# A kernel with eight attention experts: query and key projections as three float32r products, and a new order of jobs

## The chip, the cores and the metric

The program runs on one core of one Trainium2 chip. The metric is device time in microseconds (us) of one execution; three runs of the kernel before took 2319.66 to 2321.2 us, median 2320.51 us.

## The reference, cut to what matters

The input x has 4 sequences of 512 tokens with 256 features, float32. Four blocks follow one another, each added to x: cross attention to a short context, a layer of eight attention experts, a second cross attention, and a feed-forward layer with weights of plus and minus one. The change touches the second block, whose experts are self attention with 16 heads of 16 features:

```
def expert_step(acc, params):
    qw, qb_, kw, kb_, vw, vb_, ow, ob_, g = params
    q = (x @ qw.T + qb_).reshape(B, S, H, Dh).transpose(0, 2, 1, 3)
    k = (x @ kw.T + kb_).reshape(B, S, H, Dh).transpose(0, 2, 1, 3)
    v = (x @ vw.T + vb_).reshape(B, S, H, Dh).transpose(0, 2, 1, 3)
    scores = jnp.einsum('bhqd,bhkd->bhqk', q, k) * scale
    p = jax.nn.softmax(scores, axis=-1)
    o = jnp.einsum('bhqk,bhkd->bhqd', p, v)
    o = o.transpose(0, 2, 1, 3).reshape(B, S, E) @ ow.T + ob_
    return (acc + o * g[..., None], None)
```

A router picks two experts for each token and gives the gates g (zero for the experts not picked). Here x is normalised and has B = 4, S = 512, E = 256, H = 16, Dh = 16.

## The kernel before, in words

The stage `expert_stage` computes all eight experts for all four sequences: 32 pairs of an expert and a sequence, numbered m. One pair is cut into jobs:

- `project` (line 1114), four jobs a = 0 to 3 (a half c of the features for queries or keys w): 4 matmuls in float32, 128x256 each, of a weight block in `wqk` with the transposed normalised input `t.xnT`. ScalarE evacuates the result with its bias into `raw` (`project_taken`, line 1191). GpSimd (POOL) splits `raw` into a float32r high part (`project_high`, line 1351) and the rest (`split_low`, line 1358), and 12 DMAs on the SyncE queue (`move_split`, line 934) spread both over the partitions of `qs` and `ks`.
- `maxima` (line 1066), 32 steps of two matmuls on two halves of the array's rows: scores, whose row maxima VectorE takes (line 1226). They go back through `row_max` (line 1102) and a DMA into two extra rows of `qs`.
- `attend` (line 1078), 32 steps of two matmuls: the transposed scores less the maximum, exponentiated by ScalarE (line 1182).
- `values` (line 1094), 16 jobs of 4 matmuls; `project_v` (line 1126) and `add` (line 1141), two jobs each of 4 matmuls in float32, in pieces of one matmul. `evacuate`, `move_out`, `invert`, `keep`, `spread` and `norm` divide by the sums of the softmax and bring the heads back together.

PSUM has eight banks. Three pairs of banks go round among the steps of `maxima` and `attend` (`SLOTS`); bank 6 (`OUT`) is for `values`; bank 7 (`SH`) is shared by `row_max`, `project`, `project_v` and `add`, and each of these waits (`shared`) until the one before has been evacuated.

The order is written out by hand in the table `PLAN`, a list of (job, how many pairs ahead, arguments). It is run through once per round n = -3, -2, ...; every engine takes from it the jobs that it has a part in, in this order, and waits on semaphores for the rest. So the number of pairs ahead only means something among the jobs of one engine. Ahead of certain steps of the first pair the router's jobs are put in (`ROUTE_BEFORE`), and its work on ScalarE and VectorE with them.

## Time and profile before

| | us |
|---|---|
| runs of the kernel, median (lowest to highest) | 2320.51 (2319.66 to 2321.2) |
| the profiled execution, its own time | 2321.51 |
| its span in the trace | 2319.7 |
| busy within the span: TensorE matmuls | 2187.0 |
| VectorE | 1618.1 |
| ScalarE | 1437.2 |
| GpSimd | 496.6 |

The profile comes from one execution, whose own time is 1.8 us over its span and 1.0 us over the median. The expert stage lies between 176 us and about 2002 us of the span. A busy TensorE in these tables means that some matmul is under way; matmuls overlap in the records, so the starts of successive records, not their durations, say what a job costs.

### The profile page before, as it was taken

The numbers are of one execution on the slowest core, as the hardware profiler recorded it, in microseconds if no ns is written. First come the engines' busy times: TensorE is split into PE (matmuls) and PEld (weight loads), VectorE is DVE, ScalarE is ACT, GpSimd is POOL, SyncE is SP. The second block draws the span as 40 slices with busy tenths as digits, with TensorE's granted clock in tenths as the row PEclk, the third lists the DMA queues.
The fourth block names the chain that finished last, engine by engine and source line by source line (L and its number), as shares of the span: only waits on it lengthen the run. The fifth ranks groups of instructions, "written<-read, shape, count | busy, mean of one in ns | idle before, by whom it ended". The sixth has DMA issues, their size and how long they took to land. (4 is left out here: it accounts for less than half of the span.)

```text
span 2319.7 us, 33463 instructions
## 1 busy us (share of the span) xinstructions
PE 2187.0 (94%) x12756; PEld 1162.6 (50%) x12756; DVE 1618.1 (70%) x2078; ACT 1437.2 (62%) x1770; POOL 496.6 (21%) x448
## 2 busy tenths in 40 slices
PE   6987899999999999999999999999999999387999
PEld 3675444444444444444444444444444433266887
DVE  6654677777777777777777777777777774475432
ACT  2432167777777777777777777777777768245542
POOL 2413102222222222222222222222223220022000
PEclk9987699999999999999999999999999999697999
DMA  2002013222222222232222222222322220100000
GB/s 71 1 19 86 28 55 108 78 77 90 91 88 88 94 78 80 93 102 80 76 85 94 92 87 94 78 77 92 105 81 76 81 78 26 67 1 1 10 10 19
DMA packets 99680, 158.65 MB, mean 68 GB/s; under 512 B 27448, under 2 KB 27840, under 8 KB 99136
## 3 DMA queue, kind: packets, MB, share of 16 engines
q1 hardware_dynamic: 99520, 156.50, 19.7%
q8 instruction: 102, 1.67, 0.3%
q14 instruction: 58, 0.48, 0.1%
HBM read 32.70 MB, written 3.15 MB: 15 GB/s over the span
## 5 line engine op out<-in xcount | busy, mean ns | idle before, releaser
L1226 DVE TENSOR_REDUCE experts_nmx<-ps 128x2 f32<-128x1024 f32 x1024 | 1229.1, 1223 | 377.2 <-PE ps L1066 377.0
L1182 ACT ACTIVATE experts_prob<-ps 128x1024 f32<-128x1024 f32 x1024 | 1019.5, 1024 | 361.5 <-PE ps L1078 358.1
L1094 PE MATMUL ps<-experts_prob,experts_vs 128*32 128x512 f32 x4096 | 542.9, 608 | 2.0 <-ACT experts_out_sb L1215 1.0
L1066 PE MATMUL ps<-experts_ks,experts_qs 48*128 48x512 f32 x2048 | 449.4, 446 | 8.4 <-DVE experts_nmx L1226 6.3
L1078 PE MATMUL ps<-experts_qs,experts_ks 50*128 50x512 f32 x2048 | 444.9, 441 | 9.5 <-DVE experts_nmx L1226 4.4
L1078 PEld LDWEIGHTS ps<-experts_qs,experts_ks 50*128 50x128 f32 x2048 | 192.8, 185 | 291.0 <-issue 169.1
L1066 PEld LDWEIGHTS ps<-experts_ks,experts_qs 48*128 48x128 f32 x2048 | 196.0, 189 | 273.2 <-issue 124.4
L1114 PE MATMUL ps<-main_xnT,expert_weights_wqk 128*128 128x256 f32 x1024 | 271.0, 404 | 8.0 <-ACT experts_raw L1191 6.9
L1358 POOL TENSOR_TENSOR experts_parts<-experts_raw,experts_parts 128x512 fp32r<-128x512 f32 x128 | 163.6, 1280 | 513.2 <-PE ps L1078 513.2
L1114 PEld LDWEIGHTS ps<-main_xnT,expert_weights_wqk 128*128 128x128 f32 x1024 | 185.9, 194 | 82.9 <-issue 43.6
L1366 POOL TENSOR_TENSOR experts_nd<-experts_nd 128x512 f32<-128x512 f32 x64 | 81.9, 1280 | 550.1 <-DMA experts_nd<-kept 547.7
L1094 PEld LDWEIGHTS ps<-experts_prob,experts_vs 128*32 128x32 f32 x4096 | 84.3, 108 | 188.1 <-issue 173.6
L1141 PE MATMUL ps<-expert_weights_wo,experts_onT 128*128 128x256 f32 x512 | 139.5, 406 | 14.2 <-POOL experts_onT L1373 13.2
L1351 POOL CAST experts_parts<-experts_raw 128x512 fp32r<-128x512 f32 x128 | 74.8, 612 | 319.1 <-DMA experts_ks<-experts_parts 274.8
L1126 PE MATMUL ps<-expert_weights_wv,main_xnT 128*128 128x256 f32 x512 | 140.8, 409 | 0.8 <-ACT experts_raw L1191 0.8
L1191 ACT ACTIVATE experts_raw<-ps,expert_weights_wqk 128x512 f32<-128x512 f32 x128 | 87.6, 684 | 86.9 <-PE ps L1114 81.0
L1456 PE MATMUL ps<-sign_hp,main_w 128*128 128x512 f32 x512 | 123.6, 395 | 0.0
L1126 PEld LDWEIGHTS ps<-expert_weights_wv,main_xnT 128*128 128x128 f32 x512 | 92.0, 195 | 59.8 <-issue 49.4
L1141 PEld LDWEIGHTS ps<-expert_weights_wo,experts_onT 128*128 128x128 f32 x512 | 91.6, 194 | 58.5 <-issue 47.7
L1591 DVE TENSOR_TENSOR sign_hp<-main_xnT,sign_hp 128x512 fp32r<-128x512 f32 x64 | 44.3, 692 | 97.7 <-ACT sign_hp L1552 97.7
L1456 PEld LDWEIGHTS ps<-sign_hp,main_w 128*128 128x128 f32 x512 | 96.1, 188 | 21.5
L1373 POOL TENSOR_SCALAR experts_onT<-experts_nd,expert_weights_vb 128x512 f32<-128x512 f32 x64 | 100.1, 1564 | 9.5 <-POOL experts_nd L1366 4.3
(179 smaller groups left out, 1501.7 us busy)
## 6 DMA issues: line engine op xcount, KB each, us to landing
experts_qs<-experts_parts SPq DMA_DIRECT2D x384, 128.0 KB, 2.8
experts_ks<-experts_parts SPq DMA_DIRECT2D x384, 128.0 KB, 2.8
experts_nd<-experts_out_sb SPq DMA_DIRECT2D x128, 128.0 KB
experts_nd<-kept SPq DMA_DIRECT2D x128, 128.0 KB
expert_weights_wqk<-in_e_qk SPq DMA_DIRECT2D x8, 514.0 KB, 4.2
experts_qs<-experts_nm SPq DMA_DIRECT2D x256, 8.0 KB
main_x<-in_x SPq DMA_DIRECT2D x4, 512.0 KB, 6.5
expert_weights_wv<-in_e_v SPq DMA_DIRECT2D x8, 256.0 KB, 4.1
```

The source lines that it names most:

```text
L1066: last = nc.tensor.matmul(pair_of("maxima", m, a)[:, j, :], qs[m % 2][rows, slot, q * P:(q + 1) * P], ks[m % 2][rows, slot, :], start=True ...
L1078: last = nc.tensor.matmul(pair_of("attend", m, a)[:, j, :], ks[m % 2][rows, 2 * g + p, k * P:(k + 1) * P], qs[m % 2][rows, 2 * g + p, :], ...
L1094: last = nc.tensor.matmul(OUT[32 * j:32 * (j + 1), :], vs[m % 2][:, k, G4 * g + j, :, :].rearrange("p d a -> p (d a)"), prob[:, k, j, :], ...
L1114: last = nc.tensor.matmul(SH[:, half * n:(half + 1) * n], wqk[:, col:col + P], t.xnT[:, kc, tok:tok + n], start=kc == 0, stop=kc == KC - 1)
L1126: last = nc.tensor.matmul(SH[:, tile * D:(tile + 1) * D], t.xnT[:, kc, tok:tok + P], wv[m // B % 2][:, kc * D:(kc + 1) * D], start=kc == 0 ...
L1141: last = nc.tensor.matmul(SH[:, tile * D:(tile + 1) * D], onT[:, kc, q * P:(q + 1) * P], wo[m // B % 2][:, kc * D:(kc + 1) * D], start=kc ...
L1182: nc.scalar.activation(prob[:, k, 2 * p:2 * p + 2, :], pair_of("attend", m, a), ACT.Exp, scale=DH ** -0.5)\
L1191: nc.scalar.activation(raw[:, a % 2, :], SH, ACT.Identity, bias=bias).then_inc(raw_ready, 1)
L1226: nc.vector.tensor_reduce(nmx[:, q, :, slot], pair_of("maxima", m, a), AX.X, ALU.max, negate=True)\
L1358: nc.gpsimd.tensor_tensor(parts[:, a % 2, 1, :], raw[:, a % 2, :], parts[:, a % 2, 0, :].bitcast(F32), ALU.subtract)\
L1373: nc.gpsimd.tensor_scalar(onT[:, c, :], nd[c][:, 0, :], vb[:, m // B, c:c + 1], None, ALU.add).then_inc(normed, 1)
L1456: last = nc.tensor.matmul(target, w[:, k, c * P:(c + 1) * P], src[:, part, k, :], start=k == 0 and part == 0, stop=k == n - 1 and part == 1)
```

## The change

Three things are changed.

1. GpSimd splits the projections' operands into float32r parts: once per pair the 128x1024 input of that sequence (`split_x`, into `xh` and `xl`), once per expert the 128x1024 weights (`split_weights`, into `wqk_high` and `wqk_low`). Each split is a copy (high) and a subtraction (low).
2. A `project` job is now three products, high by high, high weights by low input, low weights by high input, each of two matmuls of 128x512 in float32r: 6 matmuls of 512 columns in place of 4 float32 matmuls of 256 columns. Its first job of a pair waits for `x_split`, and at a new expert for `w_split`, in place of the load of the weights.
3. `PLAN` is another table.

```
+            def split_x(r, m, _):
+                if m >= 1:
+                    r.wait(misc_made, misc_count, m - 1, "project", 3)
+                x = t.xnT[:, :, (m % B) * S:(m % B + 1) * S]
+                nc.gpsimd.tensor_copy(xh[:], x).then_inc(x_high, 1)
+                r.wait(x_high, lambda m: m + 1, m)
+                nc.gpsimd.tensor_tensor(xl[:], x, xh[:].bitcast(F32), ALU.subtract).then_inc(x_split, 1)
+
+            def split_weights(e):
+                pool.wait_ge(wqk_in, 16 * (e + 1))
+                w = wqk[:, 0:4 * KC * P]
+                nc.gpsimd.tensor_copy(wqk_high[:], w).then_inc(w_high, 1)
+                pool.wait_ge(w_high, e + 1)
+                nc.gpsimd.tensor_tensor(wqk_low[:], w, wqk_high[:].bitcast(F32), ALU.subtract).then_inc(w_split, 1)
+
+            def split_w(r, m, _):
+                if m % B == B - 1 and m < PAIRS - 1:
+                    split_weights(m // B + 1)
...
             def project(r, m, a, i):
-                (c, w), (half, kc) = divmod(a, 2), divmod(i, 2)
+                c, w = divmod(a, 2)
                 if i == 0:
                     shared(r, "project", m, a)
-                    if m % B == 0 and a == 0:
-                        r.wait(wqk_in, lambda m: 16 * (m // B + 1), m)
-                col = ((w * KC + c) * KC + kc) * P
-                tok, n = (m % B) * S + half * S // 2, S // 2
-                last = nc.tensor.matmul(SH[:, half * n:(half + 1) * n], wqk[:, col:col + P], t.xnT[:, kc, tok:tok + n],
-                                        start=kc == 0, stop=kc == KC - 1)
-                if i == PIECES - 1:
+                    if a == 0:
+                        r.wait(x_split, lambda m: m + 1, m)
+                        if m % B == 0:
+                            r.wait(w_split, lambda m: m // B + 1, m)
+                weights, x = ((wqk_high, xh), (wqk_high, xl), (wqk_low, xh))[i]
+                for kc in range(KC):
+                    col = ((w * KC + c) * KC + kc) * P
+                    last = nc.tensor.matmul(SH, weights[:, col:col + P], x[:, kc, :], start=i == 0 and kc == 0,
+                                            stop=i == 2 and kc == KC - 1)
+                if i == PIECES["project"] - 1:
                     last.then_inc(misc_made, 1)
...
             for i in range(2):
                 nc.gpsimd.memset(ks[i][:].bitcast(F32), 1.0).then_inc(k_ones, 1)
-            Rounds(pool, {"project_high": project_high, "split_low": split_low, "norm": norm})
+            split_weights(0)
+            Rounds(pool, {"split_x": split_x, "split_w": split_w, "project_high": project_high, "split_low": split_low, "norm": norm})
```

Of the table, two lines of before and two of the change:

```
-    ("maxima", 1, 28), ("move_split", 1, 0), ("attend", 0, 29), ("load_qk", 1, 0), ("project", 3, 1, 0),
-    ("project", 3, 1, 1), ("project", 3, 1, 2), ("project", 3, 1, 3), ("split_low", 0, 2), ("attend", 0, 30),
+    ("maxima", 2, 7), ("attend", 1, 2), ("project", 3, 1, 0), ("project", 3, 1, 1), ("project", 3, 1, 2),
+    ("load_qk", 1, 0), ("split_low", -1, 0),
```

In the new table the jobs of one round on TensorE are cut into 87 runs of one kind where the old one has 88; `project` lies in four runs (before five, one job being in two pieces), `project_v` in four (before three), the other kinds as before or within one.

TensorE in the middle of the stage. First before (`maxima` is L1066, `attend` L1078, `values` L1094, `project` L1114):

```order
L1078 MATMUL ps<-experts_qs,experts_ks 128x512 x2
L1066 MATMUL ps<-experts_ks,experts_qs 128x512 x4
L1114 MATMUL ps<-main_xnT,expert_weights_wqk 128x256 x4
L1066 MATMUL ps<-experts_ks,experts_qs 128x512 x2
L1078 MATMUL ps<-experts_qs,experts_ks 128x512 x2
L1066 MATMUL ps<-experts_ks,experts_qs 128x512 x2
L1114 MATMUL ps<-main_xnT,expert_weights_wqk 128x256 x2
```

Then in the change (`maxima` is L1067, `attend` L1079, `values` L1095, `project` L1118):

```order
L1079 MATMUL ps<-experts_qs,experts_ks 128x512 x2
L1118 MATMUL ps<-experts_xh,expert_weights_wqk_high 128x512 x2
L1118 MATMUL ps<-experts_xl,expert_weights_wqk_high 128x512 x2
L1118 MATMUL ps<-experts_xh,expert_weights_wqk_low 128x512 x2
L1067 MATMUL ps<-experts_ks,experts_qs 128x512 x2
L1079 MATMUL ps<-experts_qs,experts_ks 128x512 x2
L1067 MATMUL ps<-experts_ks,experts_qs 128x512 x2
L1095 MATMUL ps<-experts_prob,experts_vs 32x512 x4
L1103 MATMUL ps<-main_const,experts_nms 16x128 x4
```

A job of four matmuls has become one of six, in one piece, between the same kinds of steps.

GpSimd at the start of the expert stage, before:

```order
L1376 MEMSET experts_ks 128x4096 x2
L1351 CAST experts_parts<-experts_raw 128x512 x2
L1358 TENSOR_TENSOR experts_parts<-experts_raw,experts_parts 128x512 x2
L1351 CAST experts_parts<-experts_raw 128x512 x2
L1358 TENSOR_TENSOR experts_parts<-experts_raw,experts_parts 128x512 x2
```

and in the change (with its waits):

```order
L1401 MEMSET experts_ks 128x4096 x2
L1361 CAST expert_weights_wqk_high<-expert_weights_wqk 128x1024 [waits expert_weights_wqk_in]
L1363 TENSOR_TENSOR expert_weights_wqk_low<-expert_weights_wqk,expert_weights_wqk_high 128x1024 [waits experts_w_high]
L1353 CAST experts_xh<-main_xnT 128x1024
L1355 TENSOR_TENSOR experts_xl<-main_xnT,experts_xh 128x1024 [waits experts_x_high]
L1376 CAST experts_parts<-experts_raw 128x512 [waits experts_raw_ready]
```

Both splits come behind the two memsets and ahead of everything that the first projection feeds.

TensorE around the last `maxima` of the last pair, before:

```order
L1066 MATMUL ps<-experts_ks,experts_qs 128x512 x2
L1078 MATMUL ps<-experts_qs,experts_ks 128x512 x2
L1094 MATMUL ps<-experts_prob,experts_vs 32x512 x4
L1078 MATMUL ps<-experts_qs,experts_ks 128x512 x4
L1102 MATMUL ps<-main_const,experts_nms 16x128 x4
```

and in the change:

```order
L1067 MATMUL ps<-experts_ks,experts_qs 128x512 x2
L1079 MATMUL ps<-experts_qs,experts_ks 128x512 x2
L1145 MATMUL ps<-expert_weights_wo,experts_onT 128x256
L1095 MATMUL ps<-experts_prob,experts_vs 32x512 x4
L1079 MATMUL ps<-experts_qs,experts_ks 128x512 x4
L1145 MATMUL ps<-expert_weights_wo,experts_onT 128x256 x4
```

Behind the last `maxima` the order has 30 steps of `attend` before and 40 in the change; ahead of the first `attend` it has 30 steps of `maxima` and 10 jobs of `project` before, 38 and 9 in the change.

## Rows read from the trace of the kernel before

**Rows 1.** The page: TensorE's busy time, and and its clock in 40 slices.

```profile
PE 2187.0 (94%) x12756; PEld 1162.6 (50%) x12756; DVE 1618.1 (70%) x2078; ACT 1437.2 (62%) x1770; POOL 496.6 (21%) x448
...
PEclk9987699999999999999999999999999999697999
```

**Rows 2.** Windows (busy us per engine, clock, DMA share, GB/s): the stage, one pair.

```profile
320.00:1900.00 1580.00, 1574.47 (x9726) 732.34 (x9722) 1228.45 (x1246) 1138.71 (x1308) 383.26 (x354) 1.00 0.26 87
...
902.70:956.00 53.30, 53.23 (x332) 24.81 (x328) 41.45 (x43) 38.38 (x46) 12.99 (x12) 1.00 0.24 83
```

**Rows 3.** The page: costliest groups of instructions.

```profile
L1226 DVE TENSOR_REDUCE experts_nmx<-ps 128x2 f32<-128x1024 f32 x1024 | 1229.1, 1223 | 377.2 <-PE ps L1066 377.0
L1182 ACT ACTIVATE experts_prob<-ps 128x1024 f32<-128x1024 f32 x1024 | 1019.5, 1024 | 361.5 <-PE ps L1078 358.1
```

**Rows 4.** Timeline of TensorE (start, duration): the projections of one round.

```profile
916.51 1.99 PE L1114 MATMUL ps<-main_xnT,expert_weights_wqk 128*128 128x256 f32 x8
918.43 0.50 PE L1078 MATMUL ps<-experts_qs,experts_ks 50*128 50x512 f32 x2
...
948.28 1.13 PE L1114 MATMUL ps<-main_xnT,expert_weights_wqk 128*128 128x256 f32 x4
949.34 0.50 PE L1078 MATMUL ps<-experts_qs,experts_ks 50*128 50x512 f32 x2
```

**Rows 5.** Timeline of TensorE in the last stage: float32r matmuls of 512 columns.

```profile
2199.64 2.03 PE L1456 MATMUL ps<-sign_hp,main_w 128*128 128x512 f32 x8
2201.50 1.10 PE L1456 MATMUL ps<-sign_xp,main_w 128*128 128x512 f32 x4
```

**Rows 6.** Groups of weight loads: the projections' (page), the last stage's (2180 to 2310).

```profile
L1114 PEld LDWEIGHTS ps<-main_xnT,expert_weights_wqk 128*128 128x128 f32 x1024 | 185.9, 194 | 82.9 <-issue 43.6
...
L1456 PEld LDWEIGHTS ps<-sign_hp,main_w 128*128 128x128 f32 x384 | 72.2, 189 | 16.3
```

**Rows 7.** Timeline: TensorE's first projection, first `maxima`, first `attend`.

```profile
176.23 1.97 PE L1114 MATMUL ps<-main_xnT,expert_weights_wqk 128*128 128x256 f32 x8 [1.02 <-PEq L260]
...
180.80 7.31 PE L1009 MATMUL ps<-experts_prob,main_xnT 128*128 128x128 f32 x64
...
218.85 1.22 PE L1066 MATMUL ps<-experts_ks,experts_qs 48*128 48x512 f32 x4
...
281.79 0.41 PE L1078 MATMUL ps<-experts_qs,experts_ks 50*128 50x512 f32 x2
```

**Rows 8.** Timeline of TensorE: behind the last `maxima`, and the last `values`.

```profile
1939.82 0.40 PE L1078 MATMUL ps<-experts_qs,experts_ks 50*128 50x512 f32 x2
...
1975.59 1.99 PE L1141 MATMUL ps<-expert_weights_wo,experts_onT 128*128 128x256 f32 x8
```

**Rows 9.** Timelines of GpSimd and ScalarE at the start of the stage.

```profile
176.19 6.96 POOL L1376 MEMSET experts_ks<- 128x4096 f32 x2 [46.44 <-POOLq L260]
...
203.81 0.69 ACT L1191 ACTIVATE experts_raw<-ps,expert_weights_wqk 128x512 f32<-128x512 f32 x1 [3.87 <-PE ps L1114]
204.39 0.85 ACT L1157 ACTIVATE main_std<-main_mv,main_const 128x4 f32<-128x4 f32 x4
```

**Rows 10.** The page: GpSimd's copy and subtraction, and the load of the weights.

```profile
L1358 POOL TENSOR_TENSOR experts_parts<-experts_raw,experts_parts 128x512 fp32r<-128x512 f32 x128 | 163.6, 1280 | 513.2 <-PE ps L1078 513.2
...
L1351 POOL CAST experts_parts<-experts_raw 128x512 fp32r<-128x512 f32 x128 | 74.8, 612 | 319.1 <-DMA experts_ks<-experts_parts 274.8
...
expert_weights_wqk<-in_e_qk SPq DMA_DIRECT2D x8, 514.0 KB, 4.2
```

**Rows 11.** Timeline of GpSimd within one pair.

```profile
940.58 1.26 POOL L1366 TENSOR_TENSOR experts_nd<-experts_nd 128x512 f32<-128x512 f32 x1 [15.25 <-DMA experts_nd<-kept]
...
943.53 1.17 POOL L1351 CAST experts_parts<-experts_raw 128x512 fp32r<-128x512 f32 x2
```

**Rows 12.** Timelines of TensorE and VectorE: one step of `maxima` and its reduction.

```profile
901.51 0.40 PE L1066 MATMUL ps<-experts_ks,experts_qs 48*128 48x512 f32 x2
...
901.95 1.23 DVE L1226 TENSOR_REDUCE experts_nmx<-ps 128x2 f32<-128x1024 f32 x1 [0.44 <-PE ps L1066]
```

More of the change, by code:

```diff
@@ new lines @@
+    ("maxima", 2, 5), ("move_max", 0, 0), ("project", 3, 0, 0), ("project", 3, 0, 1), ("project", 3, 0, 2),
+    ("attend", 1, 0),
+    ("maxima", 2, 6), ("values", 0, 14), ("project_taken", 3, 0), ("attend", 1, 1),
+    ("maxima", 2, 7), ("attend", 1, 2), ("project", 3, 1, 0), ("project", 3, 1, 1), ("project", 3, 1, 2),
+    ("load_qk", 1, 0), ("split_low", -1, 0),
+    ("maxima", 2, 8), ("project_high", -1, 1), ("project_taken", 3, 1), ("attend", 1, 3), ("move_out", -1, 2),
+    ("norm", -4, 0), ("evacuate", 0, 3),
@@ new lines @@
+    ("maxima", 2, 9), ("values", 0, 15), ("row_max", 1, 1),
+    ("maxima", 2, 10), ("attend", 1, 4), ("split_low", -1, 1), ("norm", -4, 1), ("project_high", -1, 2),
+    ("maxima", 2, 11), ("max_taken", 1, 1), ("values", 1, 0), ("move_split", 1, 1), ("attend", 1, 5),
+    ("maxima", 2, 12), ("values", 1, 1), ("attend", 1, 6),
+    ("maxima", 2, 13), ("values", 1, 2), ("attend", 1, 7),
+    ("maxima", 2, 14), ("attend", 1, 8), ("invert", 0, 1), ("move_out", -1, 3), ("project", 3, 2, 0),
+    ("project", 3, 2, 1), ("project", 3, 2, 2),
@@ new lines @@
+    ("maxima", 2, 21), ("values", 1, 5), ("attend", 1, 14), ("split_low", -1, 2),
+    ("maxima", 2, 22), ("values", 1, 6), ("attend", 1, 15), ("max_taken", 2, 0),
+    ("maxima", 2, 23), ("split_x", 0, 0), ("attend", 1, 16), ("row_max", 2, 0),
+    ("maxima", 2, 24), ("move_out", 0, 0),
+    ("maxima", 2, 25), ("values", 1, 7), ("spread", -1, 1), ("attend", 1, 17), ("project_taken", 3, 3),
+    ("maxima", 2, 26), ("project", 3, 3, 0), ("project", 3, 3, 1), ("project", 3, 3, 2),
+    ("maxima", 2, 27), ("attend", 1, 18), ("attend", 1, 19), ("project_v", 2, 1, 0), ("project_v", 2, 1, 1),
@@ new lines @@
+    ("maxima", 2, 28), ("split_w", -1, 0), ("evacuate", 1, 1), ("project_v", 2, 1, 2), ("project_high", -1, 3),
+    ("project_v", 2, 1, 3),
+    ("maxima", 2, 29), ("values_taken", 2, 1), ("attend", 1, 20), ("move_split", 2, 0), ("split_low", -1, 3),
+    ("values", 1, 8), ("attend", 1, 21),
+    ("maxima", 2, 30), ("attend", 1, 22), ("add", 0, 0, 0), ("add", 0, 0, 1), ("add", 0, 0, 2), ("attend", 1, 23),
+    ("maxima", 2, 31), ("added_up", 0, 0), ("attend", 1, 24), ("add", 0, 0, 3), ("values", 1, 9),
@@ L743 @@
+    ("maxima", 3, 0), ("invert", 1, 0), ("attend", 1, 25), ("max_split", 2, 1), ("attend", 1, 26), ("add", 0, 1, 0),
+    ("add", 0, 1, 1), ("add", 0, 1, 2), ("add", 0, 1, 3), ("attend", 1, 27),
+    ("maxima", 3, 1), ("attend", 1, 28), ("project_high", 0, 0), ("values", 1, 10), ("evacuate", 1, 2),
+    ("maxima", 3, 2), ("values", 1, 11), ("attend", 1, 29), ("attend", 1, 30), ("added_up", 0, 1),
+    ("maxima", 3, 3), ("values", 1, 12), ("values", 1, 13), ("move_out", 0, 1),
 )
```

79 lines of the change are left out of this document (25 added, 54 removed).

## The prediction

> **What bounds the kernel now.** I read the page first. TensorE is busy for 94% of the span and its clock is at the full level in nearly all slices, with dips before and after the expert stage [rows 1]. The windows then give the stage and one pair in it: in the 53.3 us from 902.7 on, TensorE is busy for 53.23, VectorE for 41.45, ScalarE for 38.38 and POOL for 12.99, at a clock of 1.00, its 2.4 GHz level [rows 2]. The two large groups of VectorE and ScalarE, the row maxima (1223 ns each) and the exponentials (1024 ns each), stand idle before their work for hundreds of us, released by TensorE [rows 3]. So the stage runs at the pace of TensorE's queue, and an instruction taken out of it shortens every pair, until another chain becomes the longest.
>
> The pace as the orders need it: the first attend starts at 281.79 [rows 7]; behind the last maxima, at 1939.82, 30 attend steps are left, which with their values jobs end at about 1975.6 [rows 8]. That is 994 steps in 1658 us, 1.668 us each (53.4 us for a pair of 32), and then 30 steps in 35.8 us, 1.19 each. In that last part VectorE's steps are gone and ScalarE is nearly the bound.
>
> **Projections, the main term.** From the starts in the timeline, a whole float32 job of 8 records occupies TensorE for 918.43 - 916.51 = 1.92 us, and half a job (4 records) for 949.34 - 948.28 = 1.06 [rows 4]. Four records more cost 0.86, so a record costs 0.215 and each run has some 0.20 fixed, for changing to and from the other kinds of step. A pair has three whole jobs and one in two halves: 3 x 1.92 + 2 x 1.06 = 7.88 us. The new matmul, float32r, 512 columns, all 128 rows, is in no job of this stage, but in the last stage: 8 records from 2199.64 to 2201.50, 0.232 each [rows 5]. Six are 1.39 us. The fixed part lies between nothing (0.232 is already above the cost of a float32 record) and the 0.20 of the float32 run; I take the middle, 0.10. A job is then 1.49 us (1.39 to 1.59), a pair 5.96, and **1.92 us a pair are saved** (bounds 1.50 and 2.31). Step length: 1.668 - 1.92 / 32 = 1.608 us.
>
> Weight loads: the rows show 189 ns for a load in the last stage and 194 ns for one of the projections [rows 6], so float32r weights load no faster. The Trainium skill ("TensorE: Matmul & The Clock Gate", section on Fast Weight Load and DoubleRow) says that fast loads are on when there are 128 weights and the type isn't FP32. If float32r counted as such a type, loads would be shorter than the float32 ones; the trace disagrees, and the sum by the page would only go to the low bound of the job.
>
> **The other jobs of the new order.** Runs per round go from 88 to 87: one fewer for project, one more for project_v, the rest as before. One run is worth some 0.1 to 0.2 us, so I take no change (plus or minus 0.3 us a pair). The long jobs stay single between steps, so VectorE and ScalarE are fed about as evenly as before.
>
> **POOL.** A copy of 512 columns takes 612 ns, a subtraction 1280 [rows 10]; at 1024 columns I take twice that, 1.22 + 2.56 = 3.78 us, once per pair and once per expert: 32 x 3.78 + 8 x 3.78 = 151 us more POOL work. In a pair it goes from 13.0 to 16.8 of 51.4 us, so it costs nothing as long as it isn't late. What is late next: the split of the next pair's input waits for the fourth projection, and TensorE wants it at the next pair's first. In the new table these stand at maxima 26 and behind maxima 5: 11 steps, some 17 us, for 3.8 us of work. At a new expert the load of the weights (4.2 us to landing [rows 10]), their split (3.8) and the evacuation (0.7) come on top: 12.5 us. It fits, with 4 us to spare, seven times; project_high and split_low of the fourth job wait behind these on POOL, and with them 12 DMAs of move_split and, behind those on the SyncE queue, a move_out. Their maxima are 22 steps, 35 us, away. POOL's queue also has norm ahead, which waits 15.25 us for its DMA [rows 11]; that wait ends before project_high of the third job, and I see 5 us or more of slack. All this at nothing; if the slack is less, it is the rival below.
>
> **Start of the stage.** Before, the first projection starts at 176.23 [rows 7]. Now it stands behind POOL's memsets (176.19 + 6.96 [rows 9]) and two splits: 183.15 + 2 x 3.78 = 190.7, 14.5 us later. But the first maxima, at 218.85, hang on the router, whose chain goes through ScalarE's root at 204.39, right behind the evacuation of the sixth projection at 203.81 [rows 9]. The new order has only four projections ahead of it: two from 190.7 to 195 with their evacuations, the router's 64 matmuls, 7.2 us from 180.80 on [rows 7], to 202, two more to 206.5. So only **+2 us** are left of the 14.5. Then 38 steps of maxima instead of 30 lie ahead of the first attend. The eight more are VectorE's, 1.22 us each: **+10**. The first attend comes at 294 (bounds 286 and 304, since the clock is at its low level for part of it and shorter projections give some back).
>
> **End of the stage.** 40 steps instead of 30 behind the last maxima, at 1.19 each: 47.6 instead of 35.8, **+12**. Behind that the chain of the last add is the same.
>
> **The sum.** Between lie 1024 - 40 = 984 steps x 1.608 = 1582 us instead of 1658: **-76**. In all -76 + 12 + 12 = **-52 us**. The profiled execution took 2321.5 us, 1.0 over the median of 2320.5; 2321.5 - 52 = 2269.5, **2270 us**. Unknown costs alone: the job's bounds give 2258 to 2283, the start -8 to +10.
>
> **Rivals.**
>
> *More of it* (0.18): switches cost nothing beyond 0.232 a matmul, and the longer lead of maxima over attend takes away waits in the middle. 2.3 us a pair, 31 pairs: 2258, less if the start gives back its 8: 2250. For it: some of TensorE's switches to a step are longer than others, which a better order may cure. Against it: in the rows TensorE is without a gap already.
>
> *Less of it* (0.23): shorter projections leave less cover for the wait on the three bank pairs. Then a switch costs the full 0.20, and several steps wait 0.1 us. 1.3 us a pair: 2270 + 31 x 0.6 = 2289. For it: the waits are already near. A step of maxima holds its banks from 901.51 to 903.18, 1.67 us [rows 12], while three steps with nothing between them take TensorE 1 us.
>
> *No gain* (0.04): the pace is not TensorE's but that of the banks or of VectorE, and the time stays at 2316 to 2325. Against it: three bank pairs at 1.67 us serve 64 steps in 64 x 1.67 / 3 = 36 us, VectorE needs 41 us, and a pair takes 53.3.
>
> *Slower* (0.05): the split comes too late. POOL works in order, and its new jobs stand behind norm's wait for DMAs [rows 11] or are held by the fourth projection; TensorE then stands before the first projection of each pair, with every later maxima behind it. It costs L in each of 31 pairs against the 52 us of the sum, so it turns slower from L = 52 / 31 = 1.7 us on. At L = 3 the time is 2270 + 31 x 3 = 2363. Against it: the 17 us of slack above.
>
> **How the numbers follow.** The forecast, 2260 to 2280, has 0.50, more of it 0.18, less of it 0.23, no gain 0.04, slower 0.05. The range reaches from 2250 to 2292: it takes in the larger and the smaller gain and leaves out no gain, slower and the far ends of the others, under 2 in 10. A measurement of this kernel can tell about 0.2% (5 us) from no change. Faster by more: 0.50 + 0.18 + 0.23 and a little of no gain, 0.92; within 0.2%, 0.03; slower 0.05.
>
> **What would show it.** Right: project's 6 records 1.4 to 1.6 us from start to the next step's start; a pair of about 51.4 us with TensorE still busy throughout; first attend near 294; 46 to 49 us from the last maxima to the last values; POOL near 16.8 us a pair with no TensorE wait on its splits. Wrong: a pair of 53 us with idle TensorE ahead of L1118, released by POOL; matmuls of L1118 at over 0.25 us; VectorE's or ScalarE's releases ahead of L1067 and L1079 grown to more than 1 us a pair; or a first attend later than 304.

## The result and the profile after

The changed kernel takes 2300.26 us, the median of four runs (2292.95 to 2305.01), beside 2320.09 (2318.89 to 2321.2) for the kernel before: a ratio of 0.9912, with a 95% interval of 0.9884 to 0.994. It is faster, but by 20 us and not by the 50 forecast, and the time lies 8 us above the top of the range, 2292. The profiled execution took 2292.95 us, with a span of 2291.2, so 28.5 us less than the span of before.

The page, the engines' busy time and TensorE's clock, to be held against [rows 1]:

```profile
PE 2132.5 (93%) x12500; PEld 1107.1 (48%) x12500; DVE 1627.3 (71%) x2078; ACT 1448.6 (63%) x1770; POOL 635.5 (28%) x528
...
PEclk9986699999999999999999999999999999697999
```

Two windows, the stage and one pair in it (busy us of TensorE, its weight loads, VectorE, ScalarE, POOL, then the clock), which answer to [rows 2]:

```profile
320.00:1900.00 1580.00, 1571.95 (x9682) 701.25 (x9684) 1261.49 (x1283) 1173.64 (x1334) 512.32 (x429) 1.00 0.26 88
902.70:954.75 52.05, 51.95 (x324) 23.25 (x320) 41.16 (x43) 38.68 (x45) 16.46 (x14) 1.00 0.25 84
```

A pair takes 52.05 us in place of 53.3, and TensorE is still without a gap. POOL has 3.5 us more work a pair, and within the stage TensorE doesn't wait for it. It does so once, ahead of the very first projection, in the groups of the page:

```profile
L1118 PE MATMUL ps<-experts_xh,expert_weights_wqk_high 128*128 128x512 f32 x256 | 96.7, 460 | 16.4 <-POOL experts_xl L1355 14.8
```

The timeline of TensorE in mid-stage (start, duration) shows one job of the new kind, to be held against [rows 4]:

```profile
918.05 0.72 PE L1118 MATMUL ps<-experts_xh,expert_weights_wqk_high 128*128 128x512 f32 x2
918.61 0.63 PE L1118 MATMUL ps<-experts_xl,expert_weights_wqk_high 128*128 128x512 f32 x2
919.08 0.62 PE L1118 MATMUL ps<-experts_xh,expert_weights_wqk_low 128*128 128x512 f32 x2
919.63 0.50 PE L1079 MATMUL ps<-experts_qs,experts_ks 50*128 50x512 f32 x2
```

From start to the next step's start it is 919.63 - 918.05 = 1.58 us. By the starts, the middle product takes 0.47, the first 0.56 and the last 0.55: the extra sits at both edges of the run.

The milestones of TensorE's timeline, which answer to [rows 7, 8]: the first `maxima`, the first `attend`, the last `maxima` and the last `attend`.

```profile
228.31 1.22 PE L1067 MATMUL ps<-experts_ks,experts_qs 48*128 48x512 f32 x4
...
296.09 0.67 PE L1079 MATMUL ps<-experts_qs,experts_ks 50*128 50x512 f32 x2
...
1893.89 0.40 PE L1067 MATMUL ps<-experts_ks,experts_qs 48*128 48x512 f32 x2
...
1944.85 0.50 PE L1079 MATMUL ps<-experts_qs,experts_ks 50*128 50x512 f32 x2
```

With these the difference falls into three parts. The kernel before has its last `maxima` just ahead of [rows 8]:

```profile
1939.57 0.40 PE L1066 MATMUL ps<-experts_ks,experts_qs 48*128 48x512 f32 x2
```

| | before | after | difference | forecast |
|---|---|---|---|---|
| up to the first `attend` | 281.79 | 296.09 | +14.3 | +12 |
| from there to the last `maxima` | 1657.8 | 1597.8 | -60.0 | -76 |
| from there to the end of the span | 380.1 | 397.3 | +17.2 | +12 |
| span | 2319.7 | 2291.2 | -28.5 | -52 |

### The profile page after: what moved, and what is told of

Same layout as the page of the kernel before. It is cut to its first block and busy times, and to the rows that moved or that the text cites. A ratio compares the mean times of both kernels' runs of the same rounds, so it can differ in the third digit from the quotient of the medians.

```text
span 2291.2 us, 33056 instructions
## 1 busy us (share of the span) xinstructions
PE 2132.5 (93%) x12500; PEld 1107.1 (48%) x12500; DVE 1627.3 (71%) x2078; ACT 1448.6 (63%) x1770; POOL 635.5 (28%) x528
## 5 line engine op out<-in xcount | busy, mean ns | idle before, releaser
L1230 DVE TENSOR_REDUCE experts_nmx<-ps 128x2 f32<-128x1024 f32 x1024 | 1223.5, 1222 | 326.6 <-PE ps L1067 322.4
L1095 PE MATMUL ps<-experts_prob,experts_vs 128*32 128x512 f32 x4096 | 538.5, 604 | 6.7 <-ACT experts_out_sb L1219 4.2
L1067 PE MATMUL ps<-experts_ks,experts_qs 48*128 48x512 f32 x2048 | 444.4, 438 | 13.7 <-DVE experts_nmx L1230 8.7
L1079 PE MATMUL ps<-experts_qs,experts_ks 50*128 50x512 f32 x2048 | 444.4, 447 | 3.4 <-DVE experts_nmx L1230 1.6
L1079 PEld LDWEIGHTS ps<-experts_qs,experts_ks 50*128 50x128 f32 x2048 | 190.1, 185 | 374.7 <-issue 188.6
L1067 PEld LDWEIGHTS ps<-experts_ks,experts_qs 48*128 48x128 f32 x2048 | 194.5, 187 | 197.6 <-ACT experts_prob L1186 87.3
L1095 PEld LDWEIGHTS ps<-experts_prob,experts_vs 128*32 128x32 f32 x4096 | 84.3, 108 | 185.6 <-issue 174.7
L1145 PE MATMUL ps<-expert_weights_wo,experts_onT 128*128 128x256 f32 x512 | 139.0, 405 | 18.1 <-POOL experts_onT L1398 17.1
L1130 PE MATMUL ps<-expert_weights_wv,main_xnT 128*128 128x256 f32 x512 | 145.4, 406 | 0.1
L1118 PE MATMUL ps<-experts_xh,expert_weights_wqk_high 128*128 128x512 f32 x256 | 96.7, 460 | 16.4 <-POOL experts_xl L1355 14.8
L1130 PEld LDWEIGHTS ps<-expert_weights_wv,main_xnT 128*128 128x128 f32 x512 | 87.2, 190 | 49.8 <-issue 31.4
L1569 ACT ACTIVATE main_xnT<-ps,main_sv 128x512 f32<-128x512 f32 x64 | 44.0, 688 | 70.8 <-PE ps L1482 70.7
```

What stands on the lines that cost most here:

```text
L1067: last = nc.tensor.matmul(pair_of("maxima", m, a)[:, j, :], qs[m % 2][rows, slot, q * P:(q + 1) * P], ks[m % 2][rows, slot, :], start=True ...
L1079: last = nc.tensor.matmul(pair_of("attend", m, a)[:, j, :], ks[m % 2][rows, 2 * g + p, k * P:(k + 1) * P], qs[m % 2][rows, 2 * g + p, :], ...
L1095: last = nc.tensor.matmul(OUT[32 * j:32 * (j + 1), :], vs[m % 2][:, k, G4 * g + j, :, :].rearrange("p d a -> p (d a)"), prob[:, k, j, :], ...
L1118: last = nc.tensor.matmul(SH, weights[:, col:col + P], x[:, kc, :], start=i == 0 and kc == 0, stop=i == 2 and kc == KC - 1)
L1130: last = nc.tensor.matmul(SH[:, tile * D:(tile + 1) * D], t.xnT[:, kc, tok:tok + P], wv[m // B % 2][:, kc * D:(kc + 1) * D], start=kc == 0 ...
L1145: last = nc.tensor.matmul(SH[:, tile * D:(tile + 1) * D], onT[:, kc, q * P:(q + 1) * P], wo[m // B % 2][:, kc * D:(kc + 1) * D], start=kc ...
```

## The experiments

**The theory after the result.** The gain per pair is smaller for two reasons on TensorE's own queue: a run of float32r matmuls pays the same fixed part as a float32 run, and the new order costs a little by itself. The rival is that POOL's splits, late or in the way, cost what is missing.

The ruler for all of them is one table, added up from the records of TensorE: us per pair over 20 pairs in mid-stage, with every start-to-next-start summed by kind, so that a wait is put down to the job ahead of it. A number of 0.1 in it can be a wait or a slower change from one kind to the next.

| kernel | pair | project | maxima | attend | project_v |
|---|---|---|---|---|---|
| before | 53.23 | 7.89 | 10.17 | 10.07 | 4.05 |
| changed | 52.04 | 6.34 | 10.36 | 10.02 | 4.24 |
| the same again | 52.03 | 6.35 | 10.34 | 10.02 | 4.24 |
| new projections, old order | 54.92 | 6.83 | 10.32 | 12.57 | 4.05 |
| new order, old projections | 53.43 | 7.70 | 10.39 | 10.02 | 4.24 |
| two input splits only | 52.05 | 6.34 | 10.36 | 10.03 | 4.24 |
| two products | 50.35 | 4.50 | 10.49 | 10.05 | 4.24 |
| `project_v` in one piece | 53.23 | 6.34 | 10.50 | 11.47 | 3.85 |
| old order, two input splits | 52.73 | 6.65 | 10.30 | 10.66 | 4.05 |

`values` (15.80, at most 15.88), `add` (4.05) and `row_max` (1.21 to 1.24) stay as they are in all of them.

### The changed kernel again (e0_again)

No edit.

> The changed kernel as it is, to see why its four runs spread over 12 us where the kernel before spread over 2. Theory A (one pace, spread from outside the stage): the profile shows 52.0 us a pair again and the time stays within 2293 to 2305. Theory B (the new order has more than one steady pace): another execution shows a pair of 52.2 to 52.5 us, and the time moves with it by 31 times the difference.

Measured: 2296.69 us (2290.45 to 2301.55, six runs), ratio 0.9923 [0.99, 0.9947]. In the two profiled executions of this kernel the pair repeats to 0.02 us. Both are the fastest of their set (2292.95 and 2290.45), so no trace shows a pair of an execution at the slow end. What the record has of those is the clock granted on average: in the four runs of the changed kernel it is 0.961, 0.959, 0.956 and 0.953 for 2292.95, 2298.22, 2302.31 and 2305.01 us. The spread goes with the clock, and the clock is at its full level in the middle of the stage in every trace here, so it comes most likely from outside it (below, the start). The kernel before spreads too: 2307.39 to 2320.8 over the 16 runs beside these.

### The new projections in the old order (e1_old_order)

```
-    ("project", 3, 0, 2), ("project", 3, 0, 3)
+    ("project", 3, 0, 2)
...
-    ("split_low", 0, 2),
+    ("split_low", 0, 2), ("split_x", 1, 0), ("split_w", 0, 0),
```

in the table of before (every `project` job in three pieces), all else as changed.

> The new projections in the old table; the input's and the weights' splits stand behind split_low of the third job. Theory A (TensorE's queue sets the pace, and a job of six matmuls costs 1.59 us): a pair saves 7.88 - 4 x 1.59 = 1.5 us, 31 pairs 47 us, the later start costs 5 to 10: 2278 to 2283. Theory B (shorter projections take the cover from the waits on the bank pairs, so that an order worked out for them is needed): a pair saves under 1 us, 2295 or more.

Measured: 2386.19 us, ratio 1.0312 [1.0288, 1.0337], slower than before. The timelines of TensorE and of POOL in this kernel:

```profile
902.67 0.40 PE L1082 MATMUL ps<-experts_qs,experts_ks 50*128 50x512 f32 x2
905.16 0.70 PE L1121 MATMUL ps<-experts_xh,expert_weights_wqk_high 128*128 128x512 f32 x2 [2.09 <-POOL experts_xl L1358]
```

```profile
900.33 1.27 POOL L1386 TENSOR_TENSOR experts_parts<-experts_raw,experts_parts 128x512 fp32r<-128x512 f32 x1
901.55 1.04 POOL L1356 CAST experts_xh<-main_xnT 128x1024 fp32r<-128x1024 f32 x1
902.66 2.35 POOL L1358 TENSOR_TENSOR experts_xl<-main_xnT,experts_xh 128x1024 fp32r<-128x1024 f32 x1
```

TensorE is through with the `attend` at about 903.1 and stands until POOL's subtraction ends at 905.01. At a new expert it is worse; the waits of TensorE from 900 to 1332 (us in total, times, longest):

```profile
PE ps L1121 <- POOL expert_weights_wqk_low L1366: 10.7, 2, 5.7
PE ps L1121 <- POOL experts_xl L1358: 7.5, 6, 2.1
```

This is the mechanism of the rival "slower": the split comes too late. A pair takes 54.9 us, 53.0 to 54.5 within an expert and 58 to 61 at a new one, 2.9 more than in the new order, near the 3 us at which the rival was priced. Neither reading of the expectation had it: the time is over Theory B's 2295, but not for the reason that B gives. The new projections need an order with room for POOL.

### The new order with the old projections (e2_order_alone)

```
-                weights, x = ((wqk_high, xh), (wqk_high, xl), (wqk_low, xh))[i]
+                for q in ((0,), (1,), (2, 3))[i]:
+                    half, kc = divmod(q, 2)
...
-            split_weights(0)
```

> The new table with the float32 projections of before and no splits on GpSimd. Theory A (the order gives nothing by itself; it costs 0.4 us a pair in waits and the longer lead of maxima over attend some 8 us): 2320 + 12 + 8 = 2340, a pair at 53.6. Theory B (the new order is the better one): a pair at 53.2 or less, 2328 or less.

Measured: 2329.98 us, ratio 1.0065 [1.0042, 1.0088]. By itself the new order costs 0.65%, some 15 us (8 us between the two profiled spans, 2327.9 and 2319.7): 0.20 us a pair, 6 in all, and a first `attend` at 286.0 and 54.9 us from the last `maxima` to the last `attend`, in place of 281.79 and 32.3, for which the middle stretch has 10 steps fewer. That lies between the two readings, nearer to Theory A, and only half of A's 0.4 us a pair came. The table shows where the 0.20 comes from: one run fewer gives `project` 0.19 back, one run more takes 0.19 in `project_v`, and `maxima` take 0.22 more. So **a run's fixed part in float32 is 0.19 us**, and what the order costs is on `maxima`. Hardly any of that is a wait that the trace shows: from 320 to 1900 TensorE stands idle for 3.5 us in all, beside 2.9 before. Nearly all of it is in one place, the run of two `maxima` steps beside `row_max`. The lines are from the kernel before and from the changed kernel, which has the same table as this one:

```profile
931.72 0.74 PE L1066 MATMUL ps<-experts_ks,experts_qs 48*128 48x512 f32 x4
932.38 0.60 PE L1102 MATMUL ps<-main_const,experts_nms 128*16 128x128 f32 x4
...
946.15 0.93 PE L1067 MATMUL ps<-experts_ks,experts_qs 48*128 48x512 f32 x4
947.02 1.06 PE L1095 MATMUL ps<-experts_prob,experts_vs 128*32 128x512 f32 x8
```

The run takes 932.38 - 931.72 = 0.66 us ahead of `row_max` in the old order and 947.02 - 946.15 = 0.87 behind it in the new. Why stays open.

### Only the first two input splits (e3_two_splits)

```
+                if m >= 2:
+                    return
...
-                        r.wait(x_split, lambda m: m + 1, m)
+                        r.wait(x_split, lambda m: min(m + 1, 2), m)
```

> The changed kernel with the input split for the first two pairs only (the later pairs' splits are left out, so they use the second sequence's input); GpSimd has 3.4 us a pair less. Theory A (GpSimd's added work is hidden in the steady part): 52.0 us a pair, 2293 to 2305, the same as the changed kernel. Theory C (its work slows VectorE or ScalarE, which share memory with it, and these TensorE): a pair at 51.4 to 51.7, 2283 to 2290, with a smaller spread.

This kernel leaves out the input splits of all later pairs, which then use the second sequence's input. Measured: 2304.82 us (2290.64 to 2305.98, ten runs), ratio 0.9944 [0.9925, 0.9962]; a pair of 52.05 us against 52.03 with all splits. POOL's busy time from 320 to 1900 goes from 512 to 415 us and nothing of a pair comes back: **the input splits are hidden in the new order**. (The weights' splits stay in this kernel.) The whole time is even 8 us longer than e0_again's, and in the profiled executions nearly all of that lies ahead of the first `attend` (302.5 and 293.2), where the edit only takes work from POOL: the clock from 176 to 300 was 0.63, in e0_again 0.68.

### Two products in place of three (e4_two_products)

```
-                for kc in range(KC):
+                for kc in range(KC) if i != 1 else ():
```

> The changed kernel with two products (high by high twice) instead of three: 4 matmuls of 512 columns a job, the products with the low parts left out. It measures what the pair gives back per matmul taken out. Theory A (TensorE's queue is the pace, one matmul 0.232 us): the job costs 1.12 us, a pair 52.03 - 4 x 0.465 = 50.2 us, 2296 - 31 x 1.86 = 2239. Theory B (waits for ScalarE and VectorE take the place of shorter projections): a pair at 51 or more, 2265 or more, with the records of maxima and attend grown by half a microsecond a pair.

The edit leaves out the product of the high weights and the low input. High by high and low weights by high input stay, and not high by high twice, as the expectation has it; the number of matmuls is the same. Measured: 2254.21 us, ratio 0.9735 [0.9706, 0.9765]. TensorE's timeline:

```profile
908.79 0.73 PE L1118 MATMUL ps<-experts_xh,expert_weights_wqk_high 128*128 128x512 f32 x2
909.36 0.62 PE L1118 MATMUL ps<-experts_xh,expert_weights_wqk_low 128*128 128x512 f32 x2
909.91 0.50 PE L1067 MATMUL ps<-experts_ks,experts_qs 48*128 48x512 f32 x2
```

A pair has four jobs, so a job of four matmuls costs 4.50 / 4 = 1.125 us and one of six 6.34 / 4 = 1.585. Two more are 0.46, so **one is 0.23 and the fixed part 0.20**. A pair is 1.69 shorter for 1.84 us less of projection: TensorE is still what bounds it; 0.13 comes back on `maxima`. The pair is close to Theory A's 50.2, but the time is 15 us over its 2239. Some 5 us of that are the pair's 0.15, and the first `attend` comes at 301.4 where e0_again has 293.2.

### `project_v` in one piece (e7_merged_v)

```
-    ("maxima", 2, 17), ("keep", -1, 1), ("project_v", 2, 0, 0), ("project_v", 2, 0, 1), ("attend", 1, 11),
-    ("maxima", 2, 18), ("project_v", 2, 0, 2), ("max_split", 2, 0), ("project_v", 2, 0, 3), ("evacuate", 1, 0),
+    ("maxima", 2, 17), ("keep", -1, 1), ("project_v", 2, 0, 0), ("project_v", 2, 0, 1), ("project_v", 2, 0, 2), ("project_v", 2, 0, 3),
+    ("attend", 1, 11),
+    ("maxima", 2, 18), ("max_split", 2, 0), ("evacuate", 1, 0),
```

and the other half of `project_v` likewise ahead of `("maxima", 2, 28)`.

> The changed kernel with each project_v job in one piece of four matmuls instead of two and two: 85 runs a round instead of 87. Theory A (a change of kind costs 0.20 us wherever it stands): a pair at 51.6 us, 31 x 0.4 = 12 us less, 2284. Theory B (the pieces were put apart as cover for the waits on the bank pairs): what project_v gives back returns as waits of maxima and attend, 52.0 us or more a pair, 2296 or more.

Measured: 2334.97 us, ratio 1.0087 [1.0061, 1.0113]. `project_v` falls from 4.24 to 3.85 us, two fixed parts of 0.195, as the price has it. But `attend` rises by 1.45. Waits of TensorE from 320 to 1900:

```profile
PE ps L1067 <- ACT experts_prob L1186: 19.1, 30, 0.7
PE ps L1067 <- DVE experts_nmx L1230: 18.4, 32, 0.8
```

In the changed kernel the same two groups are

```profile
PE ps L1067 <- ACT experts_prob L1186: 1.3, 2, 0.6
PE ps L1067 <- DVE experts_nmx L1230: 1.2, 3, 0.7
```

and the timeline of e7_merged_v shows one of each kind, the first behind three steps in a row, the second behind four with one `values` job among them:

```profile
903.44 0.94 PE L1067 MATMUL ps<-experts_ks,experts_qs 48*128 48x512 f32 x4 [0.65 <-ACT experts_prob L1186]
...
920.16 0.50 PE L1067 MATMUL ps<-experts_ks,experts_qs 48*128 48x512 f32 x2 [0.56 <-DVE experts_nmx L1230]
```

This is Theory B. The pieces of `project_v` are cover: taken from between steps, they lay bare the time for which a step's banks are held. So the two runs that this edit saves aren't waste; whether three runs, as before, would do in the new order wasn't tried.

### The old order without the later input splits (e9_old_two_splits)

The edits of e1_old_order and e3_two_splits together; the later pairs again use the second sequence's input.

> The new projections in the old table, with the input split for the first two pairs only (the later pairs' splits are left out), so that in the later pairs no projection waits for a split of the input. Theory A (the old table fails on the late split alone, and TensorE's queue is the pace otherwise): pairs within an expert at 51.6 to 51.8 us, those at a new expert still longer by the split of its weights; the time 2386 - 24 x 1.6 - 7 x 2 = about 2330 or less. Theory B (the old table also lacks the cover for the bank pairs once projections are shorter): pairs within an expert at 52.5 to 53.1 though TensorE waits for no split.

Measured: 2321.11 us, ratio 1.0023 [1.0003, 1.0043]. Within an expert a pair takes 52.2 us, between what the two readings give, and nearer to the new order's 52.03; at a new expert 53.0 to 56.1, since the weights are still split late:

```profile
PE ps L1121 <- POOL expert_weights_wqk_low L1368: 3.8, 2, 2.3
```

So of the 2.9 us a pair between the old and the new order with the new projections, 2.2 come from the later pairs' input splits, most of the rest from the weights' splits. What the new order is worth with these projections is room for POOL, and hardly anything else.

### The start (e6_start, e10_apart_only, e11_first_on_vector, e8_dummies)

Before, the first `maxima` come at 218.85; now at 228.31, where +2 was forecast. The timeline of TensorE in the changed kernel has a wait of 7.31 us just behind the fourth projection:

```profile
215.20 1.09 PE L1019 MATMUL ps<-main_const,experts_prob 128*128 128x128 f32 x4 [7.31 <-DVE experts_prob L1288]
```

VectorE is at the router's 16 normalisations there. Its timeline and, for that line, the shortest, median and longest instruction in ns:

```profile
209.68 9.54 DVE L1288 TENSOR_SCALAR experts_prob<-experts_prob,main_mv,main_rstd 128x128 f32<-128x128 f32 x16
...
L1288 DVE TENSOR_SCALAR experts_prob<-experts_prob,main_mv,main_rstd x16: 330/334/2499, 209.7 to 218.9; 128x128 f32<-128x128 f32 x16
```

and in the kernel before

```profile
205.56 4.19 DVE L1284 TENSOR_SCALAR experts_prob<-experts_prob,main_mv,main_rstd 128x128 f32<-128x128 f32 x16
...
L1284 DVE TENSOR_SCALAR experts_prob<-experts_prob,main_mv,main_rstd x16: 340/341/345, 205.6 to 209.4; 128x128 f32<-128x128 f32 x16
```

In the changed kernel's second execution (e0_again) the 16 are as slow, but start earlier, and the first `maxima` come at 224.69:

```profile
205.62 9.97 DVE L1288 TENSOR_SCALAR experts_prob<-experts_prob,main_mv,main_rstd 128x128 f32<-128x128 f32 x16
```

So of the 9.5 us by which the first `maxima` came later, 5.35 are VectorE's longer work, which repeats, and 4.1 lie ahead of it, which don't. 2.1 of those are there at the first projection already, at 189.63 and 187.51; behind it the clock is at its low level up to 197.5 in the one execution and up to 191.1 in the other.

In the changed kernel POOL is at work from 209.07 to 216.31, with the split of the second pair's input in it; before, it starts at 210.26, when VectorE has just ended. Three edits of the start followed. All of them make POOL wait for the router's normalisation (`r_normed`) ahead of the second pair's split (e10_apart_only: that alone); e6_start also puts POOL's memsets behind the first splits; e11_first_on_vector has both and also gives the first split of x to VectorE.

```
                 if m >= 1:
                     r.wait(misc_made, misc_count, m - 1, "project", 3)
+                if m == 1:
+                    pool.wait_ge(r_normed, B)
...
+                if m == 0:
+                    for i in range(2):
+                        nc.gpsimd.memset(ks[i][:].bitcast(F32), 1.0).then_inc(k_ones, 1)
...
-            for i in range(2):
-                nc.gpsimd.memset(ks[i][:].bitcast(F32), 1.0).then_inc(k_ones, 1)
```

In e11_first_on_vector, ahead of VectorE's own memsets:

```
+            nc.vector.tensor_copy(xh[:], x).then_inc(x_high, 1)
+            dve.wait_ge(x_high, 1)
+            nc.vector.tensor_tensor(xl[:], x, xh[:].bitcast(F32), ALU.subtract).then_inc(x_split, 1)
```

> The changed kernel with two moves at the start of the stage: GpSimd's two memsets behind the first two splits, and the split of the second sequence's input behind the router's normalisation on VectorE. Theory A (these two cost what the start lost): the first projection 7 us earlier, VectorE's 16 operations of the router's normalisation take 4.2 us again instead of 9.5, first maxima at 213 to 218, the time 8 to 12 us lower: 2285 to 2290 in the median. Theory B (the clock in the fill decides, and an earlier start only lengthens the slow part): 2293 to 2300.

> Of the two moves at the start only one: the split of the second sequence's input behind the router's normalisation; the memsets stay ahead of the first splits. Theory A (the two moves add up: 5 us for VectorE's slowed operations, 7 for the memsets): VectorE's 16 operations at 4.2 to 5.6 us, 2290 to 2292. Theory B (the memsets were hidden, as the router's chain starts later anyway): 2285, as with both.

> Both moves at the start, and the first sequence's split on VectorE beside the weights' split on GpSimd. Theory A (the first projection waits for two splits in a row, 3.4 us each): the first projection 2 to 3 us earlier than with the two moves alone, 2282 to 2283. Theory B (the start is bound by the router's chain on ScalarE and VectorE, which the split on VectorE now delays): 2285 or more.

| kernel | us, median (range) | ratio | VectorE's 16 | first maxima | first attend |
|---|---|---|---|---|---|
| changed | 2300.26 (2292.95 to 2305.01) | 0.9912 [0.9884, 0.994] | 9.54 | 228.3 | 296.1 |
| the same again | 2296.69 (2290.45 to 2301.55) | 0.9923 [0.99, 0.9947] | 9.97 | 224.7 | 293.2 |
| e10_apart_only | 2292.34 (2291.56 to 2292.8) | 0.9907 [0.988, 0.9934] | 5.20 | 223.6 | 292.1 |
| e6_start | 2285.05 (2283.67 to 2287.33) | 0.9875 [0.9853, 0.9898] | 5.57 | 216.2 | 284.5 |
| e11_first_on_vector | 2282.58 (2280.54 to 2292.1) | 0.987 [0.984, 0.99] | 4.82 | 211.4 | 279.9 |

Keeping POOL out of VectorE's way takes 4.3 to 4.8 us from the 16 normalisations. The first `maxima` come 4.7 us ahead of the changed kernel's first execution and 1.1 ahead of its second. The memsets out of the way bring another 7.4, VectorE's help another 4.8 in the profiled executions. By the ratios e10_apart_only alone can't be told from the changed kernel; the other two are below it (the changed kernel has 0.9912, 0.9923 and, with the dummy matmuls below, 0.9917), and can't be told from each other. The slowest run of e6_start, 2287.33, is ahead of the fastest of the changed kernel's ten, 2290.45. Both compute all of the reference.

The other open point of the start is the clock. Windows from 176 to 300 of the changed kernel and of e0_again:

```profile
176.00:300.00 124.00, 84.94 (x325) 53.82 (x326) 79.62 (x131) 18.20 (x29) 36.48 (x28) 0.67 0.16 53
```

```profile
176.00:300.00 124.00, 86.61 (x340) 53.54 (x340) 80.56 (x132) 20.18 (x32) 35.46 (x29) 0.68 0.15 52
```

and e3_two_splits, which took 9.5 us longer than e0_again:

```profile
176.00:300.00 124.00, 85.58 (x305) 52.98 (x306) 75.71 (x128) 15.19 (x26) 31.88 (x24) 0.63 0.16 53
```

e8_dummies was to keep TensorE at work in its two long waits of the router, so that the clock would stay at 2.4 GHz:

```
+                if b == 0:
+                    for _ in range(26):
+                        nc.tensor.matmul(OUT, wqk_high[:, 0:P], wqk_high[:, 0:S], start=True, stop=True)
```

(and 16 of them ahead of the gates).

> The changed kernel with 42 extra matmuls whose results nobody uses, in two places of the first pair where TensorE stands idle (26 ahead of the router's transposes, 16 ahead of the first transposes of the gates). Theory A (the start's loss and the spread of the runs come from TensorE's clock at its low level in the fill): the clock at its full level in most of 208 to 290, first attend earlier by 5 to 10 us, the time 5 to 10 us lower with a spread of 3 us. Theory B (the clock doesn't decide there, VectorE's steps do): the same time and spread as the changed kernel, or a few us more.

Measured: 2295.4 us (2290.17 to 2298.49), ratio 0.9917 [0.9893, 0.9941], no different from the changed kernel. But the clock still fell to its lower level, from 216.5 to 233.6 and from 250.7 to 284.8, so the edit didn't bring about what it was to test. What the clock costs there can be read from the stretch from the first `maxima` to the first `attend`, with the granted clock in it:

| kernel | us | clock |
|---|---|---|
| changed | 67.8 | 0.68 |
| the same again | 68.5 | 0.65 |
| e6_start, e10_apart_only, e11_first_on_vector | 68.3 to 68.5 | 0.65 |
| e7_merged_v | 71.5 | 0.62 |
| e3_two_splits | 73.8 | 0.59 |
| e4_two_products | 75.8 | 0.50 |

At 0.65 and below, the lower the clock, the longer the stretch, even with the shorter projections of e4_two_products. (e8_dummies takes 70.7 us at 0.67, with extra matmuls of its own in it.) So the executions differ by where the clock falls in the start; what makes it fall at one place or another stays open.

## Why the prediction was wrong, point by point

**Right.** TensorE's queue bounds the stage, and an instruction taken out of it shortens every pair: e4_two_products gives back 1.69 of 1.84 us. POOL's input splits are hidden from TensorE (e3_two_splits), and POOL is busy for 16.5 us a pair, forecast 16.8. The first projection comes at 189.6, forecast 190.7. Eight more steps of `maxima` ahead of the first `attend` and ten more of `attend` at the end both cost time. The matmul itself is 0.23 us. Float32r weights load in 188 to 189 ns, about as fast as float32 ones [rows 6], as the sum had it. The rule of the Trainium skill ("TensorE: Matmul & The Clock Gate", section on Fast Weight Load and DoubleRow), read so that float32r counts as another type than FP32, would have given shorter loads; the trace disagrees.

**The step that failed: "I take the middle, 0.10".** The fixed part of a projection was bounded by 0 and by the 0.20 of the float32 run, and it is 0.20 (e4_two_products), as it is 0.19 in float32 (e2_order_alone). A job costs 1.585 us, the upper bound of the text, and not 1.49. Four of them are 0.38 us a pair, 12 us in all. The row to go by was at hand: the float32 runs of 8 and of 4 records give 0.20 [rows 4]. The reason given for less, that 0.232 is already above the cost of a float32 record, bears on the matmul and not on the change of kind. By itself this step would have left the forecast at 2282, within the range; it is the largest of those that failed.

**"One run is worth some 0.1 to 0.2 us, so I take no change."** This term was put at nothing and is nearly as large. `project_v` got its fourth run, +0.19, and `maxima` take 0.19 more; the run that `project` lost was already in its own sum, where five runs' worth of cost became four. Counted in full the other kinds take 52.04 - 6.34 = 45.70 us a pair in place of 53.23 - 7.89 = 45.34, so the order costs +0.36. The base of 1.668 us a step was itself a little too long, as it took in the slow steps just behind the start: 53.38 us a pair where mid-stage has 53.23. So +0.38 + 0.36 - 0.15 = +0.59 us a pair, and over the 30.75 pairs of the 984 steps that is +18.1, beside the measured 1597.8 - 1582 = **+15.8**. The steps just behind the new start make up the rest: at the mid-stage pace the stretch would be 30.75 x 52.04 = 1600.2 us long.

**The start, "+2".** The chain through ScalarE's root was followed as far as VectorE, as if the router's work there took its old time. It took 9.54 us in place of 4.19, because POOL's second split, itself hidden from TensorE, runs beside it. The first `maxima` came 9.5 us later, in e0_again 5.8. That the first `attend` missed by only 2 us is in part luck: the two stretches erred in opposite ways, with 67.8 us from the one to the other, forecast 73, and nearly the same kernel has taken 73.8 there at a lower clock (e3_two_splits).

**The end, "1.19 each".** From the last `maxima` to the last `values`, windows of the kernel after and of before:

```profile
1893.80:1947.30 53.50, 45.95 (x298) 16.49 (x296) 9.88 (x30) 42.33 (x47) 5.67 (x4) 0.97 0.07 25
```

```profile
1939.50:1975.60 36.10, 32.85 (x221) 11.14 (x219) 6.30 (x18) 31.57 (x36) 5.70 (x4) 1.00 0.09 33
```

The stretch has 13.1 us more of work on TensorE, with nine more records of `add` and 48 of `values` among it beside the ten steps, and 4.3 us more of waits. By the trace TensorE's waits there are for ScalarE, which is busy for 42.33 of 53.5 us; 4.2 us of them are for its evacuation of `OUT`, before 1.0. In all that is 17.4 us where 12 was forecast: the 1.19 us a step of the old ending didn't hold for a longer one.

**The sum.** -52 forecast, +15.8 in the middle, +5 at the end, +2 at the start: -29, and the profiled executions differ by 28.5. The median lies 7 us above the profiled execution; no step of the prediction looked for that. Of the rivals "less of it", at 2289, was the nearest. Its price of 0.6 us a pair came true, 0.59, and so did one half of its condition, the fixed part of 0.20. The other half didn't: it had shorter projections lay bare waits on the bank pairs, but the other kinds take 45.73 us a pair in the new order with the old, long projections (e2_order_alone) and 45.70 with the short ones. What it called waits is the cost of the order. It also lacked the start and the end.

**The rival "slower".** The mechanism is real and makes the new projections in the old order 3.1% slower than the kernel before (e1_old_order); the new order keeps it away.

## What to carry to other kernels

Price an operation in a queue of mixed work by its matmuls plus a fixed part per run. Take that fixed part from runs that the rows show, and not from the middle between them and nothing. An order that makes room for one engine pays for it elsewhere: count the runs, the steps ahead of the first consumer, and those left at the end when only one engine still has full work. Work called hidden from the bounding engine must be laid beside the other engines too, above all GpSimd's beside VectorE's on the path that fills the pipeline; and pieces of a job can be cover that is worth more than their fixed parts.

## What the runs showed of the hardware

**Normalisations on VectorE and work on GpSimd take turns, one instruction each.** In the changed kernel five of the 16 instructions of L1288 are long: 1423, 1056, 2499, 630 and 1424 ns, where the others take 330 to 335. GpSimd's instructions in the same stretch, from its timeline, are these, behind a copy of 0.61 us at 209.07:

```profile
209.76 1.26 POOL L1383 TENSOR_TENSOR experts_parts<-experts_raw,experts_parts 128x512 fp32r<-128x512 f32 x1
210.96 1.04 POOL L1353 CAST experts_xh<-main_xnT 128x1024 fp32r<-128x1024 f32 x1
212.08 2.34 POOL L1355 TENSOR_TENSOR experts_xl<-main_xnT,experts_xh 128x1024 fp32r<-128x1024 f32 x1
214.36 0.61 POOL L1376 CAST experts_parts<-experts_raw 128x512 fp32r<-128x512 f32 x1
215.05 1.26 POOL L1383 TENSOR_TENSOR experts_parts<-experts_raw,experts_parts 128x512 fp32r<-128x512 f32 x1
```

Each long instruction is as long as the GpSimd instruction beside it, within 0.17 us, in the same order. e0_again has the same five lengths within 3 ns, one instruction further on. With the split held back (e10_apart_only) the 16 take 5.20 us and the longest is 1343 ns. The row maxima, which VectorE reads from PSUM, don't show it: 1222 ns on average after, with 28% more POOL work, and 1223 before [rows 3]. Short copies from SBUF to SBUF within the stage do, though from 320 to 1900 TensorE waits for none of them. The line that copies the row maxima, before and after (shortest, median and longest in ns):

```profile
L1237 DVE CAST experts_nms<-experts_nmx x64: 170/176/183, 266.9 to 1941.3; 128x32 fp32r<-128x32 f32 x64
...
L1241 DVE CAST experts_nms<-experts_nmx x64: 107/171/1479, 268.8 to 1896.7; 128x32 fp32r<-128x32 f32 x64
```

The Trainium skill ("SBUF — State Buffer", section "SBUF: two separate sides") says that VectorE's second pair of ports is also GpSimd's, and that whichever starts first holds it for its whole instruction while the other is blocked, if VectorE's is in a mode that uses both ports. By "VectorE: DVE Perf Modes" (section on mode 2×_2P) a `tensor_scalar` from SBUF to SBUF is in such a mode. The trace agrees: 2499 ns beside GpSimd's 2.34 us, and nothing on the reductions from PSUM.

**A run of projection matmuls between steps has a fixed part of 0.19 to 0.20 us**, in float32 (e2_order_alone) and in float32r (e4_two_products) alike, at the 2.4 GHz level; it lies at the first and the last matmuls of the run. The steps beside it pay as well. In the changed kernel, just ahead of the job shown above and behind a `values` job:

```profile
917.16 0.50 PE L1067 MATMUL ps<-experts_ks,experts_qs 48*128 48x512 f32 x2
917.50 0.40 PE L1079 MATMUL ps<-experts_qs,experts_ks 50*128 50x512 f32 x2
917.73 0.39 PE L1067 MATMUL ps<-experts_ks,experts_qs 48*128 48x512 f32 x2
```

The step between two others takes 0.23 us, the one behind `values` 0.34, and the one ahead of `project` 918.05 - 917.73 = 0.32. So a run put between two steps that were neighbours costs its own 0.20 and some 0.10 at either one.
